# A memset and a wait behind each scatter of the first seven experts

## What was changed

Behind each scatter of a tile of experts 0 to 6 (70 scatters), GpSimd sets a buffer of its own, 128x128 bf16, to zero and waits until this is done. Nothing reads the buffer. The scatters of the last expert and those of the odd rows have nothing added.

```diff
@@ expert_phase
         yrow = [sb(f"yrow{k}", [CR, n, D]) for k, (_, n) in enumerate(BLOCKS)]
+        spare, paused = sb("spare", [P, P], BF16), sem("paused")
         odd_y, odd_y_last = sb("odd_y", [P, E1 - 1]), sb("odd_y_last", [P, 2])
@@ block.gpsimd
                     pool.indirect_dma_start(plane, bass.IndirectOffsetOnAxis(to, 0), yrow[b][:, t, :], None,
                                             bounds_check=plane.shape[0] - 1, oob_is_err=False).then_inc(put[b], 16)
+                    if e < E1 - 1:
+                        pool.memset(spare[:], 0.0).then_inc(paused, 1)
+                        pool.wait_ge(paused, CT * e + t0 + t + 1)
```

## What the kernel has to compute

```python
logits = xf @ router_w.T                      # xf: 4096 x 128
k_probs, k_idx = jax.lax.top_k(jax.nn.softmax(logits, axis=-1), 2)
k_probs = k_probs / jnp.sum(k_probs, axis=-1, keepdims=True)
# rank of each (token, choice) within its expert; 1281 places per expert
buf = jnp.zeros((E, capacity, H), x.dtype).at[flat_e, slot].add(dispatched)
h = jax.nn.silu(jnp.einsum('ech,ehf->ecf', buf, w1))       # 128 -> 512
out_buf = jnp.einsum('ecf,efh->ech', h, w2)                # 512 -> 128
pair_out = out_buf[flat_e, slot] * keep[:, None].astype(x.dtype)
combined = jnp.sum(pair_out.reshape(N, K, H) * k_probs[..., None], axis=1)
g = _silu(combined.reshape(B, T, H) + x)
x = x + s * g
```

## Baseline

| | |
|---|---|
| median of 3 runs | 1096.66 us (1096.64 to 1098.29) |
| profiled execution, own time | 1098.17 us |
| its span in the trace | 1096.4 us |
| busy over the span, PE / DVE / ACT / POOL | 988.3 / 831.5 / 776.1 / 637.7 us |
| PE busy in 985 to 1005 us | 20.00 of 20.00 us |
| POOL busy in 985 to 1005 us | 13.60 of 20.00 us |
| POOL busy in 1065 to 1097 us | 18.23 of 32.00 us |
| PE busy in 1065 to 1097 us | 0.00 us |

### Profiler output for the unedited kernel

One profiled execution on the slowest core, in us unless ns is written; L12 is line 12 of the kernel. 1 busy time (PEld: TensorE's weight loads), 2 busy tenths in 40 slices (PEclk: granted clock), 3 DMA queues, 4 the chain that ended last, 5 costly groups with the idle time before them and its releaser, 6 DMA issues. The chain is left out here.

```text
span 1096.4 us, 18406 instructions
## 1 busy us (share of the span) xinstructions
PE 988.3 (90%) x5066; PEld 423.5 (39%) x5066; DVE 831.5 (76%) x1592; ACT 776.1 (71%) x1532; POOL 637.7 (58%) x775
## 2 busy tenths in 40 slices
PE   4699999999899999967899999999999996999970
PEld 2123333333233332213344444444444444566640
DVE  5599889898798889864867777776777875577665
ACT  1067777777577777756788888888888865788861
POOL 6435445453454432354567887879787754166665
PEclk9999999999899999998999999999999998899995
DMA  2553836040405040368996887788787714522236
GB/s 57 92 96 102 179 113 142 12 93 17 81 7 101 7 87 7 100 164 240 243 236 172 234 216 209 199 238 232 184 237 199 216 46 134 206 86 63 64 111 240
DMA packets 100966, 149.72 MB, mean 137 GB/s; under 512 B 17288, under 2 KB 70253, under 8 KB 100425
## 3 DMA queue, kind: packets, MB, share of 16 engines
q1 hardware_dynamic: 95656, 139.59, 48.8%
q0 software_dynamic: 4672, 8.93, 2.8%
q10 hardware_dynamic: 544, 0.13, 0.2%
HBM read 109.41 MB, written 39.99 MB: 136 GB/s over the span
## 5 line engine op out<-in xcount | busy, mean ns | idle before, releaser
L838 ACT ACTIVATE a_probs<-a_score 128x512 f32<-128x512 f32 x512 | 291.6, 598 | 118.3 <-PE a_score L919 111.4
L1014 DVE TENSOR_REDUCE a_mx<-a_mxps 128x2 f32<-128x1024 f32 x256 | 306.4, 1210 | 51.4 <-PE a_mxps L910 45.7
L1612 POOL TENSOR_TENSOR m_hidl<-m_hid,m_hidh 128x512 f16<-128x512 f32 x203 | 234.2, 1168 | 74.6 <-ACT m_hidh L1675 70.4
L1681 ACT ACTIVATE m_h<-m_h 128x512 f32<-128x512 f32 (+1 forms) x264 | 153.7, 583 | 48.8 <-PE m_h L1799 46.9
L1895 DVE TENSOR_TENSOR m_hid<-m_h,p_gates 128x512 f32<-128x512 f32 x196 | 134.0, 688 | 65.3 <-ACT m_h L1681 61.2
L931 PE MATMUL a_ops<-a_probs,a_vst 128*32 128x512 f32 x1024 | 138.2, 612 | 0.0
L1675 ACT ACTIVATE m_hidh<-m_hid 128x512 f16<-128x512 f32 x203 | 126.2, 622 | 11.0 <-DVE m_hid L1895 10.6
L1777 PE MATMUL m_y<-m_hidh,p_wdh 128*128 128x512 f16 (+1 forms) x264 | 100.4, 380 | 9.9 <-POOL m_hidl L1612 7.8
L919 PE MATMUL a_score<-a_qstack,a_kstack 128*128 128x512 f16 x256 | 97.7, 387 | 5.0 <-ACT a_probs L838 3.3
L919 PE MATMUL a_score<-p_gates,p_raw 128*128 128x512 f16 x256 | 99.2, 389 | 2.4 <-ACT a_probs L838 0.9
L1778 PE MATMUL m_y<-m_hidh,p_wdl 128*128 128x512 f16 (+1 forms) x264 | 100.1, 379 | 0.0
(11 more groups left out here) (322 smaller groups left out, 1923.5 us busy)
## 6 DMA issues: line engine op xcount, KB each, us to landing
p_gates<-t_cw SPq DMA_DIRECT2D x256, 256.0 KB, 4.3
t_slots<-p_blank SPq DMA_DIRECT2D x8, 720.0 KB
t_qparts<-a_qparts SPq DMA_DIRECT2D x32, 128.0 KB
t_picked<-p_blank SPq DMA_DIRECT2D x8, 512.0 KB
p_raw<-up SPq DMA_DIRECT2D x8, 512.0 KB, 5.0
p_raw<-down SPq DMA_DIRECT2D x8, 512.0 KB, 5.2
p_rows<-t_slots SPq DMA_DIRECT2D x5, 720.0 KB, 5.5
a_xin<-x SPq DMA_DIRECT2D x8, 256.0 KB, 5.2
```

The costliest lines, as they stand in the source:

```text
L838: act.activation(probs[:, kt % 2, g, :], score[:, g % 2, :], ACT.Exp, scale=SCALE / (QS * QS)).then_inc(exp_done, 1)
L1014: dve.tensor_reduce(mx[ahead % 2][:, j // 2, g:g + 2], mxps[:, j % 2, :, :], AX.X, ALU.max).then_inc(mx_done, 1)
L1612: pool.tensor_tensor(hidl[0:r0, k % r, :], hid[0:r0, k % r, :], hidh[0:r0, k % r, :], ALU.subtract).then_inc(lo_done[0], 1)
L1681: act.activation(h, h, ACT.Silu, scale=1.0 / WS).then_inc(silu_done, 1)
```

## Expected

TensorE paces the expert stage until GpSimd's scatters become the limit: 70 scatters at 0.69 us more give 48 us, less 15 us slack is 33, shaded to 31. Predicted 1128 us, between 1113 and 1134; slower 0.90.

## Timing with the edit

Slower: a run takes 2.9% more time than it did.

| | before | after |
|---|---|---|
| median | 1096.92 us (1096.11 to 1098.29, 8 runs) | 1129.2 us (1127.06 to 1130.73, 8 runs) |
| span of the profiled execution | 1096.4 us | 1127.4 us |
| PE / DVE / ACT / POOL busy | 988.3 / 831.5 / 776.1 / 637.7 us | 992.8 / 830.4 / 776.9 / 652.5 us |

The changed kernel is slower: ratio 1.029, 95% interval [1.0279, 1.0301]. GpSimd is busy 14.8 us more, and that is less than half of the 31.0 us by which the span grew. TensorE is busy 4.5 us more with the same 5066 matmuls: they take longer where its granted clock fell, to a mean of 0.91 in 1045 to 1085 us (1.00 before that), after it had begun to wait.

The account below looks back on a forecast made before the run.

Parts of the forecast that it names:

- The size of a pause: Between expert-stage scatters on GpSimd: 0.02 us before the memset, 0.20 for it, 0.77 behind; gap 0.99 instead of 0.30 us.
- the prediction's reading: GpSimd's gap of 0.30 us lets the next scatter be prepared while the last runs; the new wait exposes 0.77 us.
- The slack: GpSimd's idle time waiting for VectorE's rows before the last expert's scatters absorbs about 15 us of the delay.
- The sum: The last expert's scatters and final sums keep their length and slide by 48 - 15 = 33 us, shaded to 31.
- The longer scatters: Expert-stage scatters of 1.62 us, seen once per expert, may shorten; the slide is shaded from 33 to 31 us.
- TensorE's standstill: GpSimd, over 19 us per expert against 15.7, becomes the limit; VectorE and TensorE wait for row buffers behind it, adding nothing.
- The rival in the prediction: Next scatter prepared during memset and wait: 0.2 us more each, 14 in all, slack absorbs it, 1097 us; within 0.2%: 0.08.

## Looking back

### Why the prediction was right

The prediction was 1128 us, between 1113 and 1134; measured were 1129.2 us. The main cause: GpSimd's wait for its own memset makes each of 70 scatters begin 1.00 us after the one before has ended, instead of 0.30 us, so that ten scatters take 19.6 us where TensorE needs 15.7 us per expert, and GpSimd sets the pace. The last expert's scatters stand behind this train in the same queue. With the memsets kept and the waits gone the kernel took 1096.98 us (ratio 0.999 [0.9978, 1.0003]); with a wait behind each scatter that is met at once and no memset it took 1097.58 us (1.0002 [0.9985, 1.0019]); with both 1129.2 us. Neither the memset nor a wait that is met at once costs anything here; the wait that is met late does.

**The size of a pause.** The prediction put 0.02 + 0.20 + 0.77 = 0.99 us into the gap. It came to 0.00 + 0.23 + 0.77 us. The 0.77 us was read from the kernel before, where VectorE's write ended at 982.92 us and the scatter waiting for it began at 983.69. The same 0.77 us stands behind the memsets in the changed kernel, so it does not depend on which of the two engines gives the release. Nor does every instruction of GpSimd start so late. At a place of the kernel before where no scatter follows, GpSimd waits for VectorE, adds a constant, waits for this operation of its own and goes on with a power:

```profile
852.84 0.38 DVE L1940 BATCH_NORM_AGGREGATE m_mv<-m_stats 128x2 f32<-128x6 f32 x4
...
853.32 0.23 POOL L1631 TENSOR_SCALAR m_vareps<-m_mv 128x4 f32<-128x4 f32 x1 [1.61 <-DVE m_mv L1940]
853.62 1.05 POOL L1633 TENSOR_TENSOR m_rstd<-m_vareps,m_neghalf 128x4 f32<-128x4 f32 x1
```

It starts 0.10 us after VectorE's release (853.22 to 853.32) and 0.07 us after its own (853.55 to 853.62). So most of the 0.77 us belongs to a scatter that is released late. The memset and the scatter of the changed kernel:

```profile
986.90 0.23 POOL L2197 MEMSET e_spare<- 128x128 bf16 x1
987.90 0.97 POOL L2194 DMA_INDIRECT t_picked<-e_yrow,p_rows  x1 [0.77 <-POOL e_spare L2197]
```

The time from scatter to scatter grew from 1.275 to 1.964 us, by 0.69 us as said. In the kernel with memsets and no waits the gap behind the memset was 0.17 us, so 0.60 us of the pause is lead that the wait takes away. The other 0.1 us is the memset's 0.23 us less 0.13 us by which the gap before a scatter is shorter behind a memset (0.17) than behind a scatter (0.30). That this lead is the next scatter being prepared is the prediction's reading; the traces show when a scatter starts, and not what GpSimd does in the 0.77 us before.

The Trainium skill, page "DMA: Bandwidth & Descriptors", section "Anatomy of one DMA — SWDGE (gpsimd) path", states that a semaphore wait of a DMA happens on the issuing sequencer before dispatch; the traces agree in that the scatter behind a wait starts late even though its own rows have long been there. The page puts the sequencer's dispatch at about 50 ns. That is one step of the way; from release to the recorded start this case shows 0.77 us, and this is what a wait in front of a scatter has to be priced by.

**The slack.** The prediction took 15 us of GpSimd's idle time as slack that absorbs the first part of the delay. It is there: with two memsets and waits per expert instead of ten the kernel took 1097.88 us (1.0 [0.9988, 1.0012]), and the idle time before the next expert's rows fell from 2.39 to 1.10 us. Its size was a little low. The train of the kernel before is 109.01 us, of which 70 steps of 1.275 us are 89.25, the odd rows' scatter 1.20, and longer scatters 2.05; 16.5 us are left. Small waits for rows make up the difference: they are listed under "issue" and not under VectorE, as the 0.47 us before the scatter at 988.96 us, which begins 0.77 us after VectorE's write of its rows has ended at 988.19.

**The sum.** The train, from the first scatter to the first one of the last expert, grew by 70 x 0.689 = 48.2 us, less 16.5 us of slack, less 1.3 us that lengthened scatters had taken, plus 0.14 us before the odd rows' scatter: 30.5 us, and the traces have 139.59 - 109.01 = 30.58 us. It began 0.57 us earlier, and what follows it became 1.0 us longer (35.04 to 36.03 us): 30.58 - 0.57 + 0.99 = 31.0 us, by which the span grew; the medians are 32.3 us apart. The prediction said 48 - 15 = 33, less 2, so 31. That it meets the span to the tenth is partly luck: it took 1.5 us too little slack and 0.7 us too much for the longer scatters, and put the start and the tail, together 0.4 us, at nothing.

**The longer scatters.** The prediction shaded its sum by 2 us since scatters of 1.62 us, "seen once per expert", might shorten. They are three in seven experts (964.00, 979.68 and 995.37 us), not one each, and what they have over the others is 1.96 us. In the changed kernel 0.66 us of such excess is left, in one scatter of 1.20 us (at 964.11) and one memset of 0.66 us (at 962.68). So the premise was wrong for four of seven experts, and its worth was 1.3 us, not 2. What makes a scatter long, and why it changed, stays open.

**TensorE's standstill.** The prediction held that VectorE and TensorE would wait for row buffers behind GpSimd and not in addition. VectorE's waits for landed scatters came to 36.3 us, more than the whole loss, and would be an easy story. With a second set of row buffers beside all 70 memsets and waits they fell to 5.7 us, TensorE ended 21.9 us earlier (1066.8 against 1088.7 us), and the kernel still took 1127.96 us (1.0281 [1.0264, 1.0299] to the kernel before, against 1.029 [1.0279, 1.0301] for the change). They are a consequence, as the prediction said.

**The rival in the prediction** had the next scatter prepared during the memset and its wait, so that a scatter grows by 0.2 us and the slack takes it all. Across the wait it is not so: the step grew by 0.69 us. With the memsets alone it grew by only 0.08 us.

### What to carry to other kernels

Count a wait by what it keeps from being started early. A queue of short instructions can lose more to a wait for the instruction just before than to that instruction (here 0.60 us of lead for a memset of 0.23 us). Read the price from a place in the same trace where such an instruction was released late, then compare the train with the pace of the limiting engine: up to the slack it costs nothing (14 memsets with waits), beyond it every us is paid (70 of them, 48 us less 16.5). When another engine becomes the limit of a stage, the former one shows large waits; give it the buffers it asks for before blaming them (36.3 us of such waits were worth nothing here).

### What the runs showed of the hardware that was not expected

- A scatter begins 0.17 us behind a memset but 0.30 us behind another scatter, and 0.77 us behind a late release, whether GpSimd or VectorE gave it; a tensor operation on GpSimd began 0.10 us after a late release by VectorE and 0.07 us after one by GpSimd itself (853.32 and 853.62 us in the kernel before). With memsets between them and no waits, ten scatters are stretched by only 0.08 us each, a third of a memset.
- A wait that is already met cost nothing that the trace shows: 70 of them left the gap at 0.30 us and the train at 109.01 us, the same as before.
- The Trainium skill, page "Perfetto Trace Analysis", section "GPSIMD Engine Instruction", advises timing GpSimd's instructions by start-to-start spacing rather than by reported duration. By spacing alone the steps are 1.275 us in the kernel before, 1.35 us with memsets alone and 1.96 us with memsets and waits, so the wait costs 0.61 us and the memset 0.08 us. This agrees with the 0.60 us read from the gaps; durations and gaps add up to the spacing in any profile, so no run here tests the durations themselves.
